# A stencil and adapter kernel: the order of the prologue's loads, its ghost matmuls and first copies

## The chip, the cores and the metric

One Trainium2 chip, one core of it. The time is device microseconds of one execution; the kernel before took 657.79 us (median of 3 runs, 657.69 to 658.38).

## The reference

For each of 32 images f (512x512, fp32) with its own dt and expert number:

```
df  = -(d/dx(A0 f) + d/dy(A1 f)) + 0.5 (d2/dx2(B0 f) + d2/dy2(B1 f) + d/dx d/dy(B2 f) + d/dy d/dx(B2 f))
x   = max(f + dt df, 0)                     # central differences, one-sided ones at the edges
h   = gelu(x down_W^T + down_b)             # 512 -> 128
h   = h expert_W[id]^T + expert_b[id] + domain_emb[id]      # h kept where id is out of range
out = layernorm(h up_W^T + up_b + x) * gamma + beta
```

## The kernel before

An image lies as 128 partitions x 4 rows (t) x 512 columns, so neighbours in x are the next t or the next partition and neighbours in y the next element. A stencil is a sum of terms, each image tile times a grid computed once: U and V (the neighbours in x, grids c_xp = B0 - A0 and c_xm = B0 + A0), Yp and Ym (neighbours in y), C (the centre, with the weights W from c_c), D (the cross term, a difference of Z = c_z u). PE adds them up in PSUM by transposes (with a shifted identity for U and V), which gives x transposed, as the down product wants it. An image goes in two halves (h) of 256 columns, each of two column groups (c) of 128. DVE forms Z, U, Ym and V, POOL forms D, C and Yp, and U + D is an accumulating DMA of POOL from the second half of the first image on. ScalarE scales f by dt into u_ps (PSUM, L419) and u (SBUF, L401), makes W (L429), copies x out of PSUM with ReLU (xT, L497), and does bias, gelu and the statistics of the norm. In body (L672) PE runs stencil half, up product of the image before, second half, up product, down product. Images 0 to 3 are unrolled, then a loop over pairs runs, then the last two.

Every engine has its own stream, written out by hand with semaphores; the order in a stream is the order in the code. The prologue does this:

- SP's queue (L182 to L198) loads the border rows of all images (rf, far_f), dt for each border row (dt2, four tiny loads), then seven 1 MB loads in a row: B0 (to c_c), A0 (to c_xm), image 0, B2 (to c_z), B1, A1 (to c_ym), image 1.
- ScalarE's queue (L362 to L377) loads down_W and up_W, the six row tables (4 rows of a grid at each end, L367), dt, six small vectors, the expert numbers and the expert weights (1 MB in pieces of 512 bytes).
- Ghosts: the one-sided edge formulas in x, for all images at once, are a row vector each, added later by two-column matmuls. DVE writes 26 selection entries (L697); PE multiplies the row tables by them: seven 512-column matmuls over 8 rows (L543, L544, L547, L550), the results in u_ps, y_ps and x_ps. DVE multiplies them by the border rows and adds up (row_ghosts, L740 to L766), with a wait (settle) after each dependent step. Only then does DVE form c_xp and c_xm (L789 to L796).
- Combined weights: for each of 16 experts PE multiplies expert_W by up_W (L570), ScalarE copies the result out (comb_rows, six groups, L446), SP stores the groups and later loads the row that an image needs. Two table rows are up_W itself.
- ScalarE's order after the bias terms: groups 0 and 1, u_ps and u of image 0, group 2, the scaling of c_z by 0.5 (L456), group 3, W, group 4, second half of u_ps, W, group 5. Then its body for image 0: u (L401), u_ps and W of image 1, and only behind these the copies xT of image 0.
- DVE's first_terms (L798) for the first half of image 0 follows the grids: U, V, Z, the edge of D, c_c, V - D, U + D (L820, since no DMA does it there), the y grids, Ym. c_dedge comes from POOL once both halves of c_z are scaled.

Of the kernel before, what the change touches and what calls it, by code (L numbers as in the profile page):

```python
# [5 lines left out]
def stencil_adapter_kernel(nc, x, dt_b, expert_id, A_grid, B_grid, down_W, down_b, up_W, up_b,  # L6
# [18 lines left out]
    NB, S, DD = x.shape  # L25
    A, E = down_b.shape[0], expert_b.shape[0]
# [20 lines left out]
    with ctx:  # L47
# [81 lines left out]
        names = ("u_sum yghost_ready w_ready c_done expert_in dt_in dt_ready rows_in vecs_zeroed sel_ready co_ps cz_ps cf_ps co_read cz_read cf_read staged_ready small_in gamma_ready ids_in border_in vecs_in zeroed seeded wide_ready down_in up_in "  # L129
# [50 lines left out]
        def _(sp):  # L180
# [8 lines left out]
            for q in range(4):  # L189
                sp.dma_start(dt2[NB * q:NB * q + NB, :], dt_b.rearrange("(b a) -> b a", a=1)).then_inc(s["border_in"], 16)  # L190
# [3 lines left out]
            sp.dma_start(f[:, 0, :, :], x_v[0]).then_inc(f_in[0], 16)  # L194
            sp.dma_start(c_z[:, :, :], grid_v[1][2]).then_inc(grid_in["B2"], 16)
# [62 lines left out]
        def _(pool):  # L258
            pool.memset(wide[:, :], 0.0).then_inc(s["seeded"], 1)
            for tile, value in ((minus_half, -0.5), (d_eps, DD * EPS), (one, 1.0), (ones8, 1.0)):  # L260
                pool.memset(tile[:, :], value).then_inc(s["seeded"], 1)
# [7 lines left out]

            for side in range(2):  # L270
# [89 lines left out]
        def _(act):  # L360

            act.dma_start(downN, down_W).then_inc(s["down_in"], 16)  # L362
            act.dma_start(upN.rearrange("p (c a) -> p c a", c=CB), up_W.rearrange("(c p) a -> p c a", p=P)).then_inc(s["up_in"], 16)
            for n, grid in enumerate((A_grid[0], B_grid[0], B_grid[2])):
                for side in range(2):
                    r0 = (0, S - 4)[side]
                    act.dma_start(grid_rows[4 * side:4 * side + 4, n, :], grid[r0:r0 + 4, :]).then_inc(s["rows_in"], 16)  # L367
            act.dma_start(dt_all[:, :], dt_b.partition_broadcast(P)).then_inc(s["dt_in"], 16)
# [7 lines left out]
            act.dma_start(idx_i[:, :], expert_id.rearrange("(a b) -> a b", a=1)).then_inc(s["ids_in"], 16)  # L376
            act.dma_start(expert, expert_W.rearrange("e p a -> p e a")).then_inc(s["expert_in"], 16)  # L377

            act.wait_ge(s["weights_t"], 1)
            act.activation(downT[:, :, :].rearrange("p c a -> p (c a)"), x_ps[0][:, :], ACT.Copy).then_inc(s["weights_ready"], 1)  # L380
            act.wait_ge(s["weights_t"], 2)
# [97 lines left out]
            def body(b, k):  # L479
# [11 lines left out]
                for c in range(CB):  # L491
# [6 lines left out]
                    if c == 1 and known(b):  # L498
# [4 lines left out]
                        statistics((b - 1) * 2, (2 * (k - 1)) % 4)  # L503
# [23 lines left out]
        def _(pe):  # L527

            pe.wait_ge(s["wide_ready"], 3)
            pe.wait_ge(s["down_in"], 16)  # L530
# [3 lines left out]
            pe.wait_ge(s["up_in"], 16)  # L534
            for c in range(CB):
                last = pe.transpose(x_ps[1][:, c * P:c * P + P], upN[:, c * P:c * P + P], ident)
            last.then_inc(s["weights_t"], 1)
# [3 lines left out]
            for r in range(2):  # L541
                bank = u_ps[:, :, :].rearrange("p t h -> p (t h)")[:, r * DD:r * DD + DD]
                pe.matmul(bank, sels[:, r, :], grid_rows[:, 0, :], start=True, stop=False)  # L543
                last = pe.matmul(bank, sels[:, 2 + r, :], grid_rows[:, 1, :], start=False, stop=True)  # L544
            last.then_inc(s["co_ps"], 1)
            for r in range(2):
                last = pe.matmul(y_ps[2 + r][:, :], sels[:, 4 + r, :], grid_rows[:, 2, :], start=True, stop=True)  # L547
            last.then_inc(s["cz_ps"], 1)
            pe.wait_ge(s["weights_ready"], 1)
            pe.matmul(x_ps[0][0:2 * NB, :], sels[:, 6, 0:2 * NB], grid_rows[:, 2, :], start=True, stop=True).then_inc(s["cf_ps"], 1)  # L550

            pe.wait_ge(s["vec_sum"], 1)
            pe.transpose(y_ps[1][:, 0:P], vec_a, ident).then_inc(s["vec_t"], 1)
            pe.wait_ge(s["weights_ready"], 2)
# [4 lines left out]


# [11 lines left out]
            def first_stencil():  # L572
# [5 lines left out]

                pe.wait_ge(s["cf_read"], 1)
# [104 lines left out]
        def _(dve):  # L684
            dve.memset(vec_a, 0.0).then_inc(s["vecs_zeroed"], 1)
            dve.memset(vec_b, 0.0).then_inc(s["vecs_zeroed"], 1)
            dve.memset(sels, 0.0).then_inc(s["zeroed"], 1)
# [8 lines left out]
            def select(n, p0, row, weight):  # L696
                return dve.tensor_scalar(sels[:, n, p0:p0 + NB], ones8[:, :], ident[0:8, row:row + 1], weight, ALU.mult, ALU.mult)  # L697

            for m in range(2):
                for r in range(2):  # L700
                    j = 2 * m + r
                    p0, p1 = 2 * NB * m, 2 * NB * m + NB
                    for n, first, last in ((0, 0.5 * GRAD[j], -0.5 * GRAD[3 - j]), (2, 0.5 * GRAD2[j], 0.5 * GRAD2[3 - j]),
                                           (4, 0.25 * GRAD[j], -0.25 * GRAD[3 - j])):
                        select(n + r, p0, j, first)
                        select(n + r, p1, 4 + j, last)

            select(6, 0, 7, -0.25)
            select(6, NB, 0, 0.25).then_inc(s["sel_ready"], 1)

# [6 lines left out]

            dve.wait_ge(s["ids_in"], 16)
            dve.tensor_scalar(idx_w[:, 0, :], idx_i[:, :], 0.0, float(E - 1), ALU.max, ALU.min).then_inc(s["idx_step"], 1)
            dve.tensor_scalar(idx_w[:, 1, :], idx_i[:, :], 0.0, float(KEEP0), ALU.is_lt, ALU.mult).then_inc(s["idx_step"], 1)  # L720
            dve.tensor_scalar(idx_w[:, 2, :], idx_i[:, :], float(E - 1), float(KEEPN - (E - 1)), ALU.is_gt, ALU.mult).then_inc(s["idx_step"], 1)
            dve.wait_ge(s["idx_step"], 3)
            dve.tensor_tensor(out=idx_w[:, 3, :], in0=idx_w[:, 0, :], in1=idx_w[:, 1, :], op=ALU.add).then_inc(s["idx_step"], 1)
            dve.wait_ge(s["idx_step"], 4)
            dve.tensor_tensor(out=rows[:, :], in0=idx_w[:, 3, :], in1=idx_w[:, 2, :], op=ALU.add).then_inc(s["rows_ready"], 1)

            def row_ghosts():
# [6 lines left out]
                def settle():  # L734
# [3 lines left out]
                dve.wait_ge(s["border_in"], 10 * 16)  # L738
# [7 lines left out]
                dve.tensor_tensor(out=far_z, in0=far_f, in1=x_ps[0][0:2 * NB, :], op=ALU.mult).then_inc(s["cf_read"], 1)  # L746
# [10 lines left out]
                for col, j1, j2, sign in ((0, 1, 2, 1.0), (DD - 1, DD - 2, DD - 3, -1.0)):  # L757
                    e = d[:, col:col + 1]
                    step(dve.tensor_scalar(e, z[:, col:col + 1], -sign * EDGE[0], None, ALU.mult))
                    settle()  # L760
                    for jj, wgt in ((j1, EDGE[1]), (j2, EDGE[2])):
                        step(dve.scalar_tensor_tensor(out=e, in0=z[:, jj:jj + 1], scalar=-sign * wgt, in1=e, op0=ALU.mult, op1=ALU.add))
                        settle()
# [23 lines left out]
            dve.wait_ge(grid_in["B0"], 16)  # L787
            dve.wait_ge(grid_in["A0"], 16)
            dve.tensor_tensor(out=c_xp[:, :, :], in0=c_c[:, :, :], in1=c_xm[:, :, :], op=ALU.subtract).then_inc(s["coef_ready"], 1)  # L789
            dve.wait_ge(s["coef_ready"], 1)  # L790

# [167 lines left out]
```

## Time and profile before

| what | value |
|---|---|
| median of 3 runs | 657.79 us |
| the profiled execution's own time | 658.21 us |
| its span (first to last instruction) | 656.4 us |
| PE busy | 619.6 us (94%) |
| DVE, ScalarE, POOL busy | 603.1, 542.8, 554.4 us |
| chain that ended last, share of PE | 89% |
| DMA from 10 to 26 us | 385 to 402 GB/s |
| DMA from 31 us on, as far as 46 | 226, 211 GB/s |
| granted PE clock 46 to 56, 56 to 60, 60 to 69.7 us | 0.77, 0.50, 0.50 |

Times are us from the span's start. In rows of the timeline "U<-u_ps,c_xp 128x1024 ... x1" means output, inputs, shape and count; the bracket is the idle time of the engine before it and what ended it. A merged row's first time is its start, the second its length. "ACTq" and "SPq" rows are DMA issues.

### The profile page before, as it was taken

How to read it: one execution, taken by the hardware profiler on the slowest of the kernel's cores; microseconds unless marked ns; L12 is line 12 of the kernel's file. 1: busy time of each engine (PE TensorE's matmuls, PEld its weight loads, DVE VectorE, ACT ScalarE, POOL GpSimd, SP SyncE). 2: the span in 40 equal slices, each digit the busy share in tenths (PEclk: the TensorE clock that was granted, in tenths of full speed). 3: DMA queues.
4: the chain of work that ended last, by engine and by line, in shares of the span. 5: the costliest groups of instructions: out<-in, count | busy, mean ns of one | idle time of the engine just before them, and what ended most of it. 6: DMA issues, size and time to landing. Idle time of an engine off the chain costs nothing.

```text
span 656.4 us, 12892 instructions
## 1 busy us (share of the span) xinstructions
PE 619.6 (94%) x3903; PEld 468.0 (71%) x3903; DVE 603.1 (92%) x909; ACT 542.8 (83%) x992; POOL 554.4 (84%) x484
## 2 busy tenths in 40 slices
PE   5873799999999999999999999999999999999994
PEld 2333578777778777887777777778877777777782
DVE  4769689999999999999999999999999999999975
ACT  1273588999999999999999999999999999999964
POOL 1035789999999999999999999999999999999961
PEclk9996799999999999999999999999999999999998
DMA  9854555777666666667776666666677766666452
GB/s 268 321 213 121 150 125 157 202 209 209 176 179 192 188 176 168 192 188 204 208 208 171 184 188 186 178 166 193 188 208 208 208 167 184 188 184 181 100 182 96
DMA packets 32881, 121.65 MB, mean 185 GB/s; under 512 B 3809, under 2 KB 4360, under 8 KB 28128
## 3 DMA queue, kind: packets, MB, share of 16 engines
q1 hardware_dynamic: 22320, 86.75, 35.4%
q0 software_dynamic: 9072, 33.03, 29.0%
q10 hardware_dynamic: 1472, 1.66, 0.9%
q8 instruction: 8, 0.13, 0.1%
q14 instruction: 9, 0.07, 0.0%
HBM read 50.09 MB, written 38.31 MB: 135 GB/s over the span
## 4 chain that ended last, share of the span: by engine, by line
PE 89%; DVE 4%; DMA 3%; ACT 2%; ACTq 1%; issue 1%; POOL 0%; DVEq 0%; POOLq 0%
PE x_ps L625 44%; PE x_ps L669 17%; PE y_ps L659 17%; PE y_ps L661 8%; DMA g<-in_L_cond_expert_W_dram 3%; PE x_ps L637 2%; PE y_ps L570 1%; DVE c_ym L785 1%; DVE c_yp L779 0%; DVE c_c L775 0%; ACT u_ps L419 0%; DVE c_yghost L822 0%; ACTq L367 0%; DVE g L911 0%; ACT u L401 0%
## 5 line engine op out<-in xcount | busy, mean ns | idle before, releaser
L335 POOL TENSOR_TENSOR C<-f,W 128x1024 f32<-128x1024 f32 x63 | 159.5, 2532 | 4.9 <-ACT W L429 0.8
L342 POOL TENSOR_TENSOR Yp<-u,c_yp 128x1020 f32<-128x1020 f32 (+1 forms) x63 | 149.6, 2375 | 0.0
L659 PE MATMUL y_ps<-comb,hT 128*128 128x512 f32 x256 | 131.0, 593 | 0.8 <-ACT hT L518 0.8
L669 PE MATMUL x_ps<-xT,downT 128*128 128x512 f32 x256 | 115.2, 593 | 0.7 <-ACT xT L497 0.7
L419 ACT ACTIVATE u_ps<-f,dt_u 128x1024 f32<-128x1024 f32 x64 | 71.4, 1116 | 51.0 <-DVE V L872 43.1
L661 PEld LDWEIGHTS y_ps<-wide,xbT 128*128 128x128 f32 x512 | 64.0, 140 | 67.5 <-issue 67.5
L896 DVE SCALAR_TENSOR_TENSOR y_ps<-y_ps,neg_mean,gamma 128x512 f32<-128x512 f32 x128 | 90.2, 751 | 4.6 <-ACT spent L476 4.6
L911 DVE SCALAR_TENSOR_TENSOR g<-y_ps,rstd,beta 128x512 f32<-128x512 f32 x128 | 89.7, 742 | 1.4 <-POOL rstd L349 1.2
L847 DVE TENSOR_TENSOR Z<-u_ps,c_z 128x1024 f32<-128x1024 f32 x63 | 77.2, 1225 | 13.8 <-ACT u_ps L419 10.0
L476 ACT ACTIVATE spent<-y_ps,neg_mean 128x512 f32<-128x512 f32 x128 | 86.9, 692 | 0.0
L625 PE MATMUL x_ps<-wide,Ym 128*128 128x128 f32 x504 | 76.5, 274 | 9.9 <-ACT xT L497 9.9
L872 DVE TENSOR_TENSOR V<-u_ps,D 128x1024 f32<-128x1024 f32 x63 | 77.2, 1225 | 8.4
L429 ACT ACTIVATE W<-c_c,one,dt_w 128x1024 f32<-128x1024 f32 x64 | 79.0, 1235 | 2.0 <-DVE c_c L775 1.9
L625 PE MATMUL x_ps<-wide,U 128*128 128x128 f32 x504 | 80.4, 282 | 0.0
L497 ACT ACTIVATE xT<-x_ps 128x512 f32<-128x512 f32 x128 | 71.6, 609 | 10.2 <-PE x_ps L625 10.2
L515 ACT ACTIVATE xbT<-xT,comb 128x512 f32<-128x512 f32 x124 | 78.9, 707 | 0.7 <-PE y_ps L661 0.7
L669 PEld LDWEIGHTS x_ps<-xT,downT 128*128 128x128 f32 x256 | 46.1, 190 | 46.8 <-issue 45.9
L625 PEld LDWEIGHTS x_ps<-wide,Ym 128*128 128x128 f32 x504 | 60.4, 141 | 26.6 <-issue 26.6
L472 ACT ACTIVATE spent<-y_ps 128x512 f32<-128x512 f32 x128 | 74.3, 587 | 4.9 <-PE y_ps L661 4.9
L868 DVE TENSOR_TENSOR u_ps<-u_ps,c_xm 128x1024 f32<-128x1024 f32 x63 | 77.7, 1233 | 0.0
L661 PE MATMUL y_ps<-wide,xbT 128*128 128x128 f32 x512 | 76.8, 272 | 0.0
L855 DVE TENSOR_TENSOR U<-u_ps,c_xp 128x1024 f32<-128x1024 f32 x63 | 76.6, 1215 | 0.0
(143 smaller groups left out, 1248.2 us busy)
## 6 DMA issues: line engine op xcount, KB each, us to landing
f<-in_x_dram SPq DMA_DIRECT2D x32, 1024.0 KB, 4.9
out_dram<-g SPq DMA_DIRECT2D x64, 512.0 KB, 3.0
U<-D POOLq DMA_DIRECT2D x63, 512.0 KB, 5.1
comb<-comb_dram SPq DMA_DIRECT2D x32, 258.0 KB, 4.3
comb_dram<-staged SPq DMA_DIRECT2D x1, 1032.0 KB, 4.2
c_c<-in_L_cond_B_grid_dram SPq DMA_DIRECT2D x1, 1024.0 KB, 7.3
c_xm<-in_L_cond_A_grid_dram SPq DMA_DIRECT2D x1, 1024.0 KB, 10.0
c_z<-in_L_cond_B_grid_dram SPq DMA_DIRECT2D x1, 1024.0 KB, 16.1
```

What stands on the lines that cost most here:

```text
L335: pool.tensor_tensor(out=C[:, h, :, :], in0=f[:, k, :, J], in1=W[:, :, :], op=ALU.mult).then_inc(s["c_done"], 1)
L342: pool.tensor_tensor(out=Yp[:, h, :, 0:n], in0=u[:, k, :, lo:lo + n], in1=c_yp[:, :, lo:lo + n], op=ALU.mult).then_inc(s["y_done"], 1)
L429: act.activation(W[:, :, :], c_c[:, :, H * h:H * h + H], ACT.Identity, bias=one[:, :], scale=column(dt_w[h], b)).then_inc(s["w_ready"], 1)
L476: act.activation(spent[:, j, :], y_ps[2 * (n % 2) + j][:, :], ACT.Square, bias=neg_mean[:, n, j:j + 1], accum_out=squares[:, n, j:j + 1]). ...
L515: act.activation(xbT[:, c, :], xT[:, c, :], ACT.Identity, bias=comb[:, k, DD + c:DD + c + 1]).then_inc(s["xb_ready"], 1)
L625: return pe.matmul(bank[:, t_out * P:t_out * P + P], term, place, start=start, stop=stop, is_transpose=True, skip_group_check=True)
L659: pe.matmul(y_ps[t][:, :], hT[:, t * P:t * P + P], comb[:, k, 0:DD], start=True, stop=False, skip_group_check=True)
L661: last = pe.matmul(y_ps[t][:, c * P:c * P + P], xbT[:, c, t * P:t * P + P], ident, start=False, stop=(c == CB - 1), is_transpose=True, ski ...
L669: last = pe.matmul(x_ps[(CB + k) % 2][:, :], downT[:, c, :], xT[:, c, :], start=(c == 0), stop=(c == CB - 1))
L868: dve.tensor_tensor(out=u_ps[:, :, :], in0=u_ps[:, :, :], in1=c_xm[:, :, J], op=ALU.mult).then_inc(s["xm_done"], 1)
L896: dve.scalar_tensor_tensor(out=y, in0=y, scalar=neg_mean[:, n, j:j + 1], in1=gamma[:, :], op0=ALU.add, op1=ALU.mult).then_inc(s["g_done"], 1)
L911: last = dve.scalar_tensor_tensor(out=g[:, n, j, :], in0=y_ps[2 * (n % 2) + j][:, :], scalar=rstd[:, n, j:j + 1], in1=beta[:, :], op0=ALU. ...
```

## The change

- ScalarE's queue: the row tables first (behind a memset of their tile by DVE), then up_W, the six vectors, down_W last. dt, dt2 and the expert numbers are issued by POOL; the expert weights by SP behind image 0.
- The three grids' row tables lie at partitions 0, 32 and 64 of one 72-partition tile, so one matmul adds two grids: five for seven. up_W is transposed and copied before down_W.
- DVE forms c_xp between the first and second ghost product and c_xm before the far one; the chains for the two edge columns are interleaved; the expert row arithmetic goes to the end of first_terms.
- ScalarE: downT, u_ps and u of image 0 come ahead of table group 0; c_z follows group 0; group 3 follows W.
- U + D of the first half is not formed; PE transposes U and D one after the other into the sum.
- Body of image 0 on ScalarE: the first two copies xT, then u_ps, u and W of image 1.

```diff
 # SP
-            for q in range(4):
-                sp.dma_start(dt2[...], dt_b...).then_inc(s["border_in"], 16)
             sp.dma_start(c_c...B0); sp.dma_start(c_xm...A0); sp.dma_start(f[:, 0, :, :], x_v[0])
+            sp.dma_start(expert, expert_W.rearrange("e p a -> p e a")).then_inc(s["expert_in"], 16)
             sp.dma_start(c_z...B2) ...
 # POOL, behind the affine_selects
+            pool.dma_start(dt_all[:, :], dt_b.partition_broadcast(P)).then_inc(s["dt_in"], 16)
+            for q in range(4):
+                pool.dma_start(dt2[NB * q:NB * q + NB, :], dt_b...).then_inc(s["dt2_in"], 16)
+            pool.dma_start(idx_i[:, :], expert_id...).then_inc(s["ids_in"], 16)
 # ScalarE
-            act.dma_start(downN, down_W)...; act.dma_start(upN..., up_W...)
+            act.wait_ge(s["rows_zeroed"], 1)
             for n, grid in enumerate((A_grid[0], B_grid[0], B_grid[2])):
                 for side in range(2):
-                    act.dma_start(grid_rows[4 * side:4 * side + 4, n, :], grid[r0:r0 + 4, :])
-            act.dma_start(dt_all[:, :], ...)
+                    r0, p0 = (0, S - 4)[side], 32 * n + 4 * side
+                    act.dma_start(grid_rows[p0:p0 + 4, :], grid[r0:r0 + 4, :]).then_inc(s["rows_in"], 16)
+            act.dma_start(upN...)
             ... six vectors ...
-            act.dma_start(idx_i...); act.dma_start(expert...)
+            act.dma_start(downN, down_W).then_inc(s["down_in"], 16)
...
-            act.wait_ge(s["bias_ready"], CB)
-            for n in range(2):
-                comb_rows(n)
+            act.wait_ge(s["weights_t"], 2)
+            act.activation(downT..., x_ps[0][:, :], ACT.Copy).then_inc(s["weights_ready"], 1)
             scale_half(0, 0, 0)
             scale_by_dt(0, 0)
-            comb_rows(2)
+            act.wait_ge(s["bias_ready"], CB)
+            comb_rows(0)
             act.wait_ge(grid_in["B2"], 16)
             ... c_z halves ...
-            comb_rows(3)
+            comb_rows(1)
+            comb_rows(2)
             act.wait_ge(s["seeded"], 5)
             centre_weights(0, 0, 0)
+            comb_rows(3)
             comb_rows(4)
...
-                if isinstance(b, int) and b == 0:
-                    scale_by_dt(1, 1)
-                    scale_half(1, 1, 0)
-                    centre_weights(1, 1, 0)
...
-                    if c == 1 and known(b):
+                    if c == 1:
                         if not last:
                             scale_half(b + 1, 1 - k, 0)
                             scale_by_dt(b + 1, 1 - k)
                             centre_weights(b + 1, 1 - k, 0)
-                        statistics((b - 1) * 2, (2 * (k - 1)) % 4)
+                        if known(b):
+                            statistics((b - 1) * 2, (2 * (k - 1)) % 4)
 # PE: tables, up, tables, far, vectors, bias terms, down
+            for r in range(2):
+                last = pe.matmul(bank, sels[:, r, :], grid_rows, start=True, stop=True)      # A0 and B0 in one
...
-                pe.wait_ge(s["u_sum"], 1)
                 for c in range(2):
-                    for t in range(T):
-                        add(c, U[:, 0, t, :], (t - 1) % T, shift_up if t == 0 else ident)
+                    for term in (U, D):
+                        for t in range(T):
+                            add(c, term[:, 0, t, :], (t - 1) % T, shift_up if t == 0 else ident)
 # DVE
+            dve.memset(grid_rows, 0.0).then_inc(s["rows_zeroed"], 1)
...
                 dve.tensor_tensor(out=ra0, in0=rf, in1=u_ps..., op=ALU.mult).then_inc(s["co_read"], 1)
+                plus_grid()
                 dve.wait_ge(s["cz_ps"], 1)
                 ... two products with y_ps ...
+                minus_grid()
                 dve.wait_ge(s["cf_ps"], 1)
...
+            def plus_grid():     # waits for B0 and A0, c_xp = c_c - c_xm, zeroes its first row
+            def minus_grid():    # c_xm = c_c + c_xm, masks its last row
...
-                dve.tensor_tensor(out=U[:, 0, :, :], in0=U[:, 0, :, :], in1=D[:, 0, :, :], op=ALU.add).then_inc(s["u_sum"], 1)
...
                 centre_grid(1)
+                expert_rows()    # the five small idx_w / rows instructions, moved
```

## Rows read from the trace of the kernel before

**Rows 1.** Chain of waits in order of time, prologue: start us, us, what.
```profile
7.25 18.97 DMA g<-in_L_cond_expert_W_dram
```

**Rows 2.** Busy time by engine in two stretches, granted PE clock, DMA share, GB/s.
```profile
69.70:75.00 5.30, 5.28 (x26) 5.30 (x27) 4.57 (x6) 0.78 (x2) 5.17 (x4) 0.50 0.43 161
200.00:400.00 200.00, 200.00 (x1334) 155.20 (x1332) 195.46 (x288) 182.16 (x336) 190.62 (x156) 1.00 0.68 188
```

**Rows 3.** PE in order of time: start us, us, operation, idle before it.
```profile
9.86 2.07 PE L543 MATMUL u_ps<-D,Z 8*128 8x512 f32 x2 [1.77 <-DMA D<-in_L_cond_B_grid_dram]
...
26.35 11.90 PE L570 MATMUL y_ps<-upT,g 128*128 128x512 f32 x22 [1.27 <-DMA g<-in_L_cond_expert_W_dram]
...
69.72 1.08 PE L625 MATMUL x_ps<-wide,Ym 128*128 128x128 f32 x4 [9.92 <-ACT xT L497]
```

**Rows 4.** DVE in order of time, 12 to 34 us, same columns.
```profile
12.93 0.29 DVE L716 TENSOR_TENSOR V<-V 128x128 f32<-128x128 f32 x1 [2.38 <-DMA V<-in_L_cond_down_b_dram]
13.31 0.17 DVE L719 TENSOR_SCALAR idx_w<-idx_i 1x32 f32<-1x32 int32 x1
...
17.15 1.22 DVE L740 TENSOR_TENSOR xT<-xT,u_ps 128x1024 f32<-128x1024 f32 x1 [3.07 <-PE u_ps L544]
20.49 0.69 DVE L743 TENSOR_TENSOR C<-xT,y_ps 128x512 f32<-128x512 f32 x1 [2.12 <-PE y_ps L547]
...
22.39 0.68 DVE L746 TENSOR_TENSOR spent<-spent,x_ps 64x512 f32<-64x512 f32 x1 [0.61 <-PE x_ps L550]
...
33.08 0.49 DVE L796 TENSOR_SCALAR c_xm<-c_xm,mask 128x512 f32<-128x512 f32 x1
```

**Rows 5.** DMA issues in order of time, SP's queue and ScalarE's.
```profile
2.65 1.36 ACTq L367 DMA_DIRECT2D D<-in_L_cond_B_grid_dram  x4
...
6.32 0.28 ACTq L375 DMA_DIRECT2D V<-in_L_cond_down_b_dram  x1
...
3.56 1.82 SPq L190 DMA_DIRECT2D dt<-in_condB_dt_dram  x4
...
5.90 0.43 SPq L193 DMA_DIRECT2D c_xm<-in_L_cond_A_grid_dram  x1
```

**Rows 6.** DMA issues by line, first 90 us: count, KB, us from issue to landing.
```profile
c_xm<-in_L_cond_A_grid_dram SPq DMA_DIRECT2D x1, 1024.0 KB, 10.0
```

**Rows 7.** ScalarE in order of time.
```profile
32.28 0.60 ACT L446 ACTIVATE staged<-y_ps 128x512 f32<-128x512 f32 x1 [0.26 <-PE y_ps L570]
...
39.83 2.02 ACT L456 ACTIVATE c_z<-c_z 128x1028 f32<-128x1028 f32 x2
```

**Rows 8.** DVE in order of time, 40 to 67 us.
```profile
40.94 1.23 DVE L805 TENSOR_TENSOR Z<-u_ps,c_z 128x1024 f32<-128x1024 f32 x1 [1.98 <-ACT c_z L456]
...
42.56 2.64 DVE L775 TENSOR_TENSOR c_c<-c_c,g 128x1024 f32<-128x1024 f32 x1
...
46.36 1.21 DVE L820 TENSOR_TENSOR U<-U,D 128x1024 f32<-128x1024 f32 x1
47.50 2.34 DVE L822 TENSOR_TENSOR c_yghost<-c_ym,w_edge 128x32 f32<-128x32 f32 x1
...
51.08 3.40 DVE L785 TENSOR_TENSOR c_ym<-c_ym,g 128x1024 f32<-128x1024 f32 x1
...
54.72 1.21 DVE L828 TENSOR_TENSOR Ym<-u_ps,c_ym 128x1020 f32<-128x1020 f32 x1
...
57.24 1.23 DVE L847 TENSOR_TENSOR Z<-u_ps,c_z 128x1024 f32<-128x1024 f32 x1
...
65.49 1.23 DVE L872 TENSOR_TENSOR V<-u_ps,D 128x1024 f32<-128x1024 f32 x1
```

**Rows 9.** POOL in order of time.
```profile
46.62 3.17 POOL L290 TENSOR_TENSOR C<-f,W 128x1024 f32<-128x1024 f32 x1 [2.50 <-ACT W L429]
51.06 2.35 POOL L292 TENSOR_TENSOR Yp<-u,c_yp 128x1024 f32<-128x1024 f32 x1 [1.27 <-DVE c_yp L779]
...
62.84 1.07 POOL L325 DMA_DIRECT2D U<-D  x1
```

More of the change, by code:

```diff
@@ L259, in _ @@
             pool.memset(wide[:, :], 0.0).then_inc(s["seeded"], 1)
-            for tile, value in ((minus_half, -0.5), (d_eps, DD * EPS), (one, 1.0), (ones8, 1.0)):
+            for tile, value in ((minus_half, -0.5), (d_eps, DD * EPS), (one, 1.0), (ones, 1.0)):
                 pool.memset(tile[:, :], value).then_inc(s["seeded"], 1)
@@ L529, in _ @@
             pe.wait_ge(s["wide_ready"], 3)
+            pe.wait_ge(s["rows_in"], 96)
+            pe.wait_ge(s["sel_ready"], 1)
+            for r in range(2):
+                bank = u_ps[:, :, :].rearrange("p t h -> p (t h)")[:, r * DD:r * DD + DD]
+                last = pe.matmul(bank, sels[:, r, :], grid_rows, start=True, stop=True)
+            last.then_inc(s["co_ps"], 1)
+            pe.wait_ge(s["up_in"], 16)
+            for c in range(CB):
+                last = pe.transpose(x_ps[1][:, c * P:c * P + P], upN[:, c * P:c * P + P], ident)
+            last.then_inc(s["weights_t"], 1)
+            for r in range(2):
+                last = pe.matmul(y_ps[2 + r][:, :], sels[:, 2 + r, :], grid_rows, start=True, stop=True)
+            last.then_inc(s["cz_ps"], 1)
+            pe.wait_ge(s["weights_ready"], 1)
+            pe.matmul(x_ps[1][0:2 * NB, :], sels[:, 4, 0:2 * NB], grid_rows, start=True, stop=True).then_inc(s["cf_ps"], 1)
+            pe.wait_ge(s["vec_sum"], 1)
+            pe.transpose(y_ps[1][:, 0:P], vec_a, ident).then_inc(s["vec_t"], 1)
+            pe.wait_ge(s["vec_ready"], 1)
+            for c in range(CB):
+                last = pe.matmul(y_ps[0][:, c * P:c * P + ROWS], upT[:, c * P:c * P + P], vecT[:, 0:ROWS], start=True, stop=True)
+            last.then_inc(s["bias_ps"], 1)
             pe.wait_ge(s["down_in"], 16)
@@ L533, in _ @@
             last.then_inc(s["weights_t"], 1)
[L534 to L537, printed above, removed]
-            pe.wait_ge(s["rows_in"], 96)
-            pe.wait_ge(s["sel_ready"], 1)
[L541 to L554, printed above, removed]
-            pe.wait_ge(s["vec_ready"], 1)
-            for c in range(CB):
-                last = pe.matmul(y_ps[0][:, c * P:c * P + ROWS], upT[:, c * P:c * P + P], vecT[:, 0:ROWS], start=True, stop=True)
-            last.then_inc(s["bias_ps"], 1)
             pe.wait_ge(s["bias_ready"], CB)
@@ L694, in _, with select @@
             dve.wait_ge(s["zeroed"], 1)
-            def select(n, p0, row, weight):
-                return dve.tensor_scalar(sels[:, n, p0:p0 + NB], ones8[:, :], ident[0:8, row:row + 1], weight, ALU.mult, ALU.mult)
+            def select(n, p0, grid, row, weight):
+                K = slice(32 * grid, 32 * grid + 8)
+                k = 32 * grid + row
+                return dve.tensor_scalar(sels[K, n, p0:p0 + NB], ones[K, :], ident[K, k:k + 1], weight, ALU.mult, ALU.mult)
             for m in range(2):
@@ L702, in _ @@
                     p0, p1 = 2 * NB * m, 2 * NB * m + NB
[L703 to L709, printed above, removed]
+                    for n, grid, first, last in ((0, 0, 0.5 * GRAD[j], -0.5 * GRAD[3 - j]), (0, 1, 0.5 * GRAD2[j], 0.5 * GRAD2[3 - j]),
+                                                 (2, 2, 0.25 * GRAD[j], -0.25 * GRAD[3 - j])):
+                        select(n + r, p0, grid, j, first)
+                        select(n + r, p1, grid, 4 + j, last)
+            select(4, 0, 2, 7, -0.25)
+            select(4, NB, 2, 0, 0.25).then_inc(s["sel_ready"], 1)
             dve.wait_ge(s["dt_in"], 16)
@@ L756, in row_ghosts @@
                 step(dve.tensor_tensor(out=d[:, 1:DD - 1], in0=z[:, 0:DD - 2], in1=z[:, 2:DD], op=ALU.subtract))
[L757 to L759 removed]
+                ends = ((0, 1, 2, 1.0), (DD - 1, DD - 2, DD - 3, -1.0))
+                for col, j1, j2, sign in ends:
+                    step(dve.tensor_scalar(d[:, col:col + 1], z[:, col:col + 1], -sign * EDGE[0], None, ALU.mult))
+                for n in (1, 2):
                     settle()
[L761 to L763 removed]
+                    for end in ends:
+                        e = d[:, end[0]:end[0] + 1]
+                        step(dve.scalar_tensor_tensor(out=e, in0=z[:, end[n]:end[n] + 1], scalar=-end[3] * EDGE[n], in1=e, op0=ALU.mult, op1=ALU.add))
+                settle()
                 step(dve.tensor_tensor(out=total, in0=a, in1=d, op=ALU.add))
                 settle()
+                dve.wait_ge(s["dt2_in"], 64)
                 dve.tensor_scalar(ghosts[:, :], total, dt2[:, :], None, ALU.mult).then_inc(s["ghosts_ready"], 1)
+            def plus_grid():
+                dve.wait_ge(grid_in["B0"], 16)
+                dve.wait_ge(grid_in["A0"], 16)
+                dve.tensor_tensor(out=c_xp[:, :, :], in0=c_c[:, :, :], in1=c_xm[:, :, :], op=ALU.subtract).then_inc(s["coef_ready"], 1)
+                dve.wait_ge(s["coef_ready"], 1)
+                dve.memset(c_xp[0:1, 0, :], 0.0).then_inc(s["coef_ready"], 1)
+            def minus_grid():
+                dve.tensor_tensor(out=c_xm[:, :, :], in0=c_c[:, :, :], in1=c_xm[:, :, :], op=ALU.add).then_inc(s["coef_ready"], 1)
+                dve.wait_ge(s["coef_ready"], 3)
+                dve.wait_ge(s["picks_ready"], 2)
+                dve.tensor_scalar(c_xm[:, T - 1, :], c_xm[:, T - 1, :], mask[:, :], None, ALU.mult).then_inc(s["coef_ready"], 1)
             row_ghosts()
@@ L785, in column_grids @@
                 dve.tensor_tensor(out=c_ym[:, :, J], in0=c_ym[:, :, J], in1=B1s[:, :, J], op=ALU.add).then_inc(s["coef_ready"], 1)
[L787 to L790, printed above, removed]
-            dve.memset(c_xp[0:1, 0, :], 0.0).then_inc(s["coef_ready"], 1)
-            dve.tensor_tensor(out=c_xm[:, :, :], in0=c_c[:, :, :], in1=c_xm[:, :, :], op=ALU.add).then_inc(s["coef_ready"], 1)
-            dve.wait_ge(s["coef_ready"], 3)
-            dve.wait_ge(s["picks_ready"], 2)
-            dve.tensor_scalar(c_xm[:, T - 1, :], c_xm[:, T - 1, :], mask[:, :], None, ALU.mult).then_inc(s["coef_ready"], 1)
             def first_terms():
                 dve.wait_ge(s["coef_ready"], 4)
+                dve.wait_ge(s["weights_t"], 2)
+                dve.wait_ge(s["vec_t"], 1)
                 dve.wait_ge(s["u_ps_ready"], 1)
```

48 lines of the change are left out of this document (21 added, 27 removed).

## Prediction

> **What bounds the kernel now.** I read the busy time by engine in stretches first. Over 200 us in the middle PE is busy all of the time, 200.00 of 200.00, while DVE has 195.46, POOL 190.62 and ScalarE 182.16 [rows 2]: the loop is PE's, and PE waits for nobody there. So whatever brings PE sooner to its first unbroken work (stencil of image 0, second half, at 69.72 [rows 3]) moves the end by the same time, as long as the loop is unchanged, which it is for every image but the first. Then I followed the chain of waits from 69.72 back, and the engines in order of time. PE at 69.72 had been idle 9.92 us for ScalarE's copies xT [rows 3]. These stood in ScalarE's order behind u_ps of image 1, which waits for DVE's V at L872; V ended at 65.49 + 1.23 = 66.72 [rows 8]. V ends a DVE chain that is nearly unbroken from c_c at 42.56 [rows 8]. That had waited for c_z, which ScalarE scaled at 39.83 [rows 7] behind three groups of table rows, and those behind the expert weights, 18.97 us on their way [rows 1]. DVE alone would not have been ready much sooner: its ghost rows waited 3.07, 2.12 and 0.61 us for PE [rows 4].
>
> **First part: when DVE can start on the two x grids.** The ghost sum needs the row tables, the six small vectors and x's border. The last vector is issued at 6.32 [rows 5] and the sum waiting for all six ran at 12.93 [rows 4]. ScalarE's queue starts about 0.9 later, since it waits for a memset of DVE (at about 1.6, an estimate), but it leaves out the down weights and dt ahead of the vectors, so their issue ends where it did. The first product, L740, then starts near 13.2 and takes 1.22 [rows 4]: 14.4. Behind it now stands c_xp, which needs both x grids. The later one was issued at 5.90 [rows 5] and took 10.0 [rows 6]: 15.9. Four dt loads of 1.82 together leave SP's queue ahead of it [rows 5], so 14.0 if only the issue counts and 15.9 if the transfers ahead are the limit; the expert bytes no longer run beside it. I take 14.6. Bounds for the start of c_xp: 14.0 to 15.9.
>
> **Second part: DVE's work up to U.** From L740 at 17.15 to the end of L796 at 33.57 are 16.42 us; less the two idle times inside, 2.12 and 0.61, that is 13.7 of work [rows 4]. The same instructions run after the change, in another order: plus_grid and minus_grid stand where DVE waited for PE. Less L740 itself (1.22), and less some 0.3 since the two edge columns now share their three waits (six waits become three), 12.2 remain: 14.6 + 12.2 = 26.8. U and V are each as long as Z, about 1.2 from start to start [rows 8], so Z starts at 29.2, and c_c 1.62 later, as in 40.94 to 42.56: 30.8. Before it was 42.56. Gain 11.8.
>
> **Does ScalarE keep up?** PE's row-table matmuls: DVE was released at 17.15 after four from 9.86, at 20.49 after six, at 22.39 after seven [rows 3, 4], 1.8 us each. Five instead of seven, as the first two grids now sit at different partitions of one operand. The tables are issued last near 3.7 [rows 5] and were used at 9.86 behind two large weights; now they lead the queue. Landing at 7.0 (about the shortest way, 3.3 after the issue, an estimate) to 9.8; I take 8.0. Then 5 x 1.8 and four transposes of up (1.1, as four 128-column ones at 69.72 [rows 3]) end at 18.1. From the seventh matmul to the first expert matmul were 22.39 to 26.35 [rows 3, 4], with the bias terms between; the weights' landing ended that wait. The same 3.9 gives 22.0. The expert weights must be there: behind three 1 MB loads instead of beside all of them I expect them at 21 to 22. The down transposes fit in PE's wait for the bias copies. The fourth table copy started 32.28 - 26.35 = 5.93 after the first expert matmul [rows 3, 7]; u_ps, u and downT (some 3.7 on ScalarE) fit before it. So 27.9, end 28.4, then c_z's two halves, 2.0 [rows 7], end 30.3, and the small product c_dedge and its reduction come due at 30.5 in DVE's order. ScalarE and DVE tie: every microsecond that tables or expert weights come later than assumed is lost from the gain nearly in full. Bounds for c_c from this side: nothing lost (tables at 7.0) to 1.7 lost (tables at 9.8).
>
> **Third part: U + D leaves DVE.** It took from 46.36 to 47.50, 1.14 [rows 8]. PE does eight more transposes instead (about 1 us at full clock, 2 at half); PE idles for several us before Ym is ready, so they cost nothing unless PE's expert matmuls end 3 us later than I have. What comes next is not simply 1.14 earlier, since DVE and POOL exclude each other on tensors in SBUF: c_yghost, 128x32, took 2.34 and ended with POOL's C at 49.8; c_ym took 3.40 beside Yp, 1.2 of it after Yp's end [rows 8, 9]. Whoever goes first, c_yp, C, c_ym and Yp add up in a row, 1.15 + 2.35 + 1.15 + 2.35 = 7.0, from 46.5 to 53.5 on the old clock of times, then 0.2 and Ym's 1.2: 55.0 against 55.93 [rows 8]. Gain 0.95; bounds 0.8 to 1.14. Expert_rows, five instructions of 0.17 [rows 4], comes in before the Z at 57.24 [rows 8], where nothing hides it: they stood in a wait for PE before. Cost 0.7. Net gain 0.3; it can hardly be below 0.
>
> **Fourth part: copies ahead of u.** ScalarE now copies the first two columns of x as soon as PE has them (about 59.8 on the old clock, while DVE is still busy), so the wait for V at 66.72 is PE's own: 69.72 - 66.75 = 3.0 gained. Late next is u of image 1, which moves behind u_ps (2.0 like c_z's pair [rows 7]); POOL's first column and D of image 1 start about 1 us later; V of image 1 needs that D, and PE needs that V only after the rest of image 0's stencil and the down product, so this is covered. PE needs U + D of the first image by its fourth group: issued at 62.84 [rows 9], some 5 us to land, and PE comes to it at 66.75 + 2.9 = 69.6. Free. That stretch ran at a granted clock of 0.50, 1.2 GHz, for 5.3 us [rows 2], after 9.92 us idle; idle is about 7.5 now, and I keep the same clock.
>
> **The queues that were passed.** POOL issues six small loads ahead of its w_edge memsets, about 1.07 each if like the one at 62.84 [rows 9], end near 9; its memsets are not needed until c_dedge. dt arrives 4.5 to 6.4 after its issue (my estimate from POOL's accumulating transfers): 9, before the vectors. On SP c_z, the second and third grids and image 1 are issued with the expert weights ahead; total bytes are the same, c_z is needed at 28.4 against some 24, A1 at 34.
>
> The price of the POOL loads is a place for the notes. In the Trainium skill, page "SBUF — State Buffer", section "SBUF: two separate sides", a load issued by POOL has its descriptors written by POOL, which is locked out while DVE runs a two-port operation. By that rule each of the six could wait for DVE in turn, the four loads of dt2 for c_xp and c_xm among others, and the result would be some 1.5 us later. No row of this kernel has a load issued by POOL in that stretch.
>
> **Sum.** 11.8 + 0.3 + 3.0 = 15.1 us. The profiled execution took 658.21 (span 656.4): 643.1. The median before, 657.79, is 0.4 below it: 642.7.
>
> **Rivals.**
> (a) The expert weights or tables come late. For: rows 1 shows weights that took 18.97 in small pieces; behind f they hold up all after them. If they took 8 us by themselves they would land near 25.5, the fourth copy end at 32, c_z at 33.9, c_c at 34.5: gain 15.1 - 3.7 = 11.4, 646.3. Against: the DMA kept some 380 GB/s and more in the stretch in which these weights ran beside the grids (the table of the profile above). Chance 0.18.
> (b) POOL's dt2 late by the lock: ghosts 1.5 later, 644.2. Against: the operations on 8 partitions are short and leave gaps. 0.06.
> (c) Better: PE's shorter idle leaves it at 2.4 GHz for the first 5.3 us [rows 2], half of that saved, 2.6: 640.1. Against: the shorter pause ahead of Ym's transposes was also followed by 0.50 (56 to 60 us in the table of the profile above). 0.09.
> (d) Slower: image 1 enters the loop with u late, POOL's D and its accumulating transfer stay behind, and PE waits in each image. 30 images: from 0.5 us each it eats the 15 us, at 0.7 the time is 643 + 21 = 664. Against: DVE and POOL have 4.5 and 9.4 us spare in 200 [rows 2] and later images wait for PE's own results, so a lag dies out. 0.04.
> (e) The change does not do what it says, because V's chain has another start (A0's grid, or c_z held by its own load): no gain beyond 1 us. 0.03.
>
> **Numbers.** The forecast holds 0.60. Its own range is 641.5 (tables early, c_xp at 14.0, ScalarE ahead) to 645; with (a), (b) and (c) 639.8 to 647.5. A change of 0.2%, 1.3 us, is about what repeated runs tell from none. Faster 0.93, same 0.03, slower 0.04.
>
> **What would show it.** c_c (L775's instruction) near 30.8 and the expert matmuls from 22; c_xp before the second product and DVE idle under 3 us between 13 and 33; no U + D on DVE; PE's first unbroken work at about 54.7 (69.7 - 15.1), less than 0.3 after V; middle 200 us still full on PE. Wrong if DVE waits for c_z or u_ps after 26.8, if c_xp waits for a grid beyond 16, or if PE has gaps after 60.

## The result, and the profile after

The changed kernel takes 649.78 us (median of 4 runs, 648.70 to 650.18) against 658.07 (4 runs, 657.69 to 658.38): ratio 0.9872, 95% interval 0.9855 to 0.9889, a gain of 8.3 us where 15.1 was forecast. The profiled execution took 648.70 with a span of 646.9; it stands 9.5 below the profiled one of before and is the fastest of its four. Against the forecast the profiled execution is 5.6 us late (643.1) and the median 7.1 (642.7); the traces below account for the 5.6, and the rest is the distance of this execution from its median.

The chain of waits of the changed kernel, in order of time (start us, us, what), shows where the prologue now starts:

```profile
3.97 14.19 DMA U<-in_L_cond_up_W_dram
...
18.20 1.12 PE x_ps L539 x4
...
59.88 2.82 PE x_ps L622 x12
```

The 18.97 us of the expert weights [rows 1] are gone from it, but the 256 KB of up_W have taken their place with 14.19. Before, the same load, issued at 1.19, took 5.7. PE's second half of image 0 starts at 59.88 against 69.72 [rows 3]: 9.8 earlier, where 54.7 had been forecast (15.0 earlier). DVE of the changed kernel in order of time (start us, us, operation, idle before):

```profile
18.83 0.29 DVE L716 TENSOR_TENSOR V<-V 128x128 f32<-128x128 f32 x1 [10.09 <-DMA V<-in_L_cond_down_b_dram]
19.04 1.21 DVE L731 TENSOR_TENSOR xT<-xT,u_ps 128x1024 f32<-128x1024 f32 x1
20.17 2.28 DVE L767 TENSOR_TENSOR c_xp<-c_c,c_xm 128x2048 f32<-128x2048 f32 x1
...
32.08 1.22 DVE L804 TENSOR_TENSOR U<-u_ps,c_xp 128x1024 f32<-128x1024 f32 x1
...
34.90 1.22 DVE L807 TENSOR_TENSOR Z<-u_ps,c_z 128x1024 f32<-128x1024 f32 x1 [0.47 <-ACT c_z L457]
...
36.53 2.63 DVE L785 TENSOR_TENSOR c_c<-c_c,g 128x1024 f32<-128x1024 f32 x1
...
40.32 0.18 DVE L822 TENSOR_TENSOR c_yghost<-c_ym,w_edge 128x32 f32<-128x32 f32 x1
40.43 1.22 DVE L789 TENSOR_TENSOR c_yp<-g,c_ym 128x1028 f32<-128x1028 f32 x1
41.75 3.19 DVE L795 TENSOR_TENSOR c_ym<-c_ym,g 128x1024 f32<-128x1024 f32 x1
44.87 2.35 DVE L824 TENSOR_TENSOR c_yghost<-c_yghost,yg_part 128x32 f32<-128x32 f32 x1
...
47.35 1.21 DVE L828 TENSOR_TENSOR Ym<-u_ps,c_ym 128x1020 f32<-128x1020 f32 x1
...
50.38 1.21 DVE L858 TENSOR_TENSOR Z<-u_ps,c_z 128x1024 f32<-128x1024 f32 x1
```

DVE sits idle for 10.09 us until the sixth small vector has landed, at 18.8 instead of 12.9 [rows 4]. From c_xp on DVE runs as forecast, but 5.6 us late: c_xp at 20.17 for 14.6, U 11.9 behind it (12.2 forecast), c_c at 36.53 for 30.8. PE's path is late too, by up_W itself, and PE's expert matmuls with it:

```profile
28.23 15.36 PE L565 MATMUL y_ps<-upT,g 128*128 128x512 f32 x32
```

They start at 28.23 where 22 had been forecast. ScalarE's c_z hangs on them, and with the 0.47 us that DVE waited for it this second path ended last. The queues in order of time, ScalarE's (ACTq) and then SP's (SPq):

```profile
3.97 0.44 ACTq L372 DMA_DIRECT2D U<-in_L_cond_up_W_dram  x1
...
7.28 0.30 ACTq L379 DMA_DIRECT2D V<-in_L_cond_down_b_dram  x1
...
3.96 0.44 SPq L193 DMA_DIRECT2D c_xm<-in_L_cond_A_grid_dram  x1
...
5.19 1.34 SPq L195 DMA_DIRECT2D g<-in_L_cond_expert_W_dram  x1
6.58 9.51 SPq L196 DMA_DIRECT2D c_z<-in_L_cond_B_grid_dram  x1
```

Two things can be seen. up_W and the vectors are issued from 3.97 to 7.28, all behind the first two grids (c_c at 3.50, c_xm at 3.96), where before up_W was issued at 1.19 and four of the six vectors ahead of c_xm's 5.90 [rows 5]. And SP needs 9.51 us to issue the load behind the expert weights. The number of packets of each queue in one microsecond tells what goes on (kind: packets, MB, share of 16 engines). q1 is SP's queue, q10 ScalarE's and q0 POOL's. First the changed kernel from 10 to 11 us:

```profile
q1 hardware_dynamic: 50, 0.38, 90.1%
q10 hardware_dynamic: 53, 0.03, 9.0%
q0 software_dynamic: 48, 0.00, 2.7%
```

and the kernel before from 5 to 6 us, when up_W ran there:

```profile
q10 hardware_dynamic: 263, 0.13, 65.1%
q1 hardware_dynamic: 43, 0.15, 62.6%
```

In the changed kernel the packets of the queues are nearly equal in number, 50, 53 and 48, though one queue moves 0.38 MB with them and the other two 0.03 and next to nothing. ScalarE's 512-byte packets come at 53 in a microsecond against 263. The counts of before are not equal because SP's queue was nearly quiet in the first half of that microsecond (5 packets beside 204 of ScalarE's) and at work in the second (38 beside 59).

### The profile page after: what moved, and what is told of

The parts are those of the page before. It is cut to its first block, busy times and chain, and to the rows that moved or that the text cites. A ratio compares the mean times of both kernels' runs of the same rounds, so it can differ in the third digit from the quotient of the medians.

```text
span 646.9 us, 12899 instructions
## 1 busy us (share of the span) xinstructions
PE 611.6 (95%) x3907; PEld 463.8 (72%) x3907; DVE 602.8 (93%) x909; ACT 542.3 (84%) x991; POOL 559.0 (86%) x490
## 4 chain that ended last, share of the span: by engine, by line
POOL 61%; issue 20%; PE 9%; DVE 4%; DMA 2%; ACT 2%; POOLq 1%; ACTq 0%; DVEq 0%
POOL Yp L347 20%; POOL C L340 12%; POOL D L321 9%; POOL D L323 8%; POOL U L330 5%; PE x_ps L622 4%; POOL var_eps L352 3%; POOL rstd L354 3%; DMA U<-in_L_cond_up_W_dram 2%; PE x_ps L666 2%; PE y_ps L656 1%; POOL Ym L337 1%; POOL Z L316 1%; DVE c_ym L795 1%; ACT u L402 1%
```

## The experiments

Theory T, formed on these rows: where both queues have work, the DMA engines take their packets in turn, so each of up_W's 512 packets of 512 bytes pays for a packet of a grid; the vectors stand behind them. Rival R: the 2048 pieces of the expert weights, now on SP's queue, which needed 9.51 us for its next issue, hold up what ScalarE issues. Line numbers below are each kernel's own.

**up_first: up_W first on ScalarE's queue.**

```diff
+            act.dma_start(upN..., up_W...).then_inc(s["up_in"], 16)
             act.wait_ge(s["rows_zeroed"], 1)
             ... row tables ...
-            act.dma_start(upN..., up_W...).then_inc(s["up_in"], 16)
```

> The changed kernel with one load moved: up_W is issued first on ScalarE's queue (at about 0.7 us, as before the change), the row tables and the six vectors behind it. Theory T (the loads of ScalarE's queue and of SP's queue share the DMA engines packet by packet, so up_W's 512 pieces of 512 bytes, now issued at 3.97 among the grids, each pay for a grid packet): up_W lands near 6, the vectors by 13, the first ghost product starts near 13.3 instead of 19.0, and the time falls by 5 us, to 643.5 to 645.5. Rival R (the expert weights' many pieces on SP's queue, whose next issue took 9.5 us, hold up everything that ScalarE issues later): up_W lands early, but the vectors still come at 17 to 19, the first product stays at 18 to 19, and the time stays at 649 to 650.

Measured: 642.78 (642.27 to 643.30) against 657.41, ratio 0.9780 (0.9767 to 0.9794). up_W took 4.6 from its issue at 0.72. DVE of this kernel in order of time:

```profile
12.70 0.29 DVE L716 TENSOR_TENSOR V<-V 128x128 f32<-128x128 f32 x1 [3.52 <-DMA V<-in_L_cond_down_b_dram]
12.90 1.21 DVE L731 TENSOR_TENSOR xT<-xT,u_ps 128x1024 f32<-128x1024 f32 x1
14.68 2.29 DVE L767 TENSOR_TENSOR c_xp<-c_c,c_xm 128x2048 f32<-128x2048 f32 x1 [0.56 <-DMA c_xm<-in_L_cond_A_grid_dram]
...
26.59 1.22 DVE L804 TENSOR_TENSOR U<-u_ps,c_xp 128x1024 f32<-128x1024 f32 x1
...
30.27 2.84 DVE L785 TENSOR_TENSOR c_c<-c_c,g 128x1024 f32<-128x1024 f32 x1
```

These are the forecast's times within 0.5 us (c_xp 14.6, U 26.8, c_c 30.8), and with one load moved back the time is the forecast's too (642.7). The expert weights stayed on SP's queue, and its next issue took 10.87 us here, yet the vectors came at 12.7: R falls. The time is a little below what T had named, 643.5.

**expert_act: the expert weights back on ScalarE's queue, behind down_W; all else as changed.**

```diff
-            sp.dma_start(expert, expert_W...).then_inc(s["expert_in"], 16)
 ...
             act.dma_start(downN, down_W).then_inc(s["down_in"], 16)
+            act.dma_start(expert, expert_W...).then_inc(s["expert_in"], 16)
```

> The changed kernel with the expert weights back on ScalarE's queue, behind down_W. Theory T: up_W still alternates with the grids, so it and the vectors land at 17 to 19 as in the changed kernel, and the expert weights, 2048 pieces behind them, land later than 28; time 650 to 656. Rival R: with the expert weights off SP's queue its issues don't block, up_W lands by 11 and the vectors by 13, and the time is 644 to 647 unless the expert weights come late.

Measured: 652.93, ratio 0.9931 (0.9917 to 0.9944). up_W lands later still, 16.7 after its issue (20.7), and the vectors come at 23.7. SP's issues no longer block (1.67 for c_z). The reason shows in the packets from 16 to 17 us of this kernel:

```profile
q1 hardware_dynamic: 49, 0.39, 93.5%
q10 hardware_dynamic: 49, 0.02, 8.4%
```

and from 16 to 17 us of the changed kernel:

```profile
q1 hardware_dynamic: 113, 0.23, 82.5%
q10 hardware_dynamic: 109, 0.06, 25.2%
```

There SP's queue was already at the expert weights' small packets, and ScalarE's small ones came through twice as fast. Moving the expert weights to SP had thus helped up_W rather than hurt it, by 3.2 us of the time (649.8 to 652.9) or, by the two ratios, 3.9.

**up_2k: up_W in 128 pieces of 2048 bytes, in its late place.**

```diff
-            act.dma_start(upN.rearrange("p (c a) -> p c a", c=CB), up_W.rearrange("(c p) a -> p c a", p=P))
+            act.dma_start(upN, up_W.rearrange("(p c) a -> p (c a)", c=CB))
 ...
-            act.activation(upT[:, :], x_ps[1][:, :], ACT.Copy)
+            act.activation(upT[:, :].rearrange("p (q c) -> p c q", c=CB), x_ps[1][:, :].rearrange("p (c q) -> p c q", c=CB), ACT.Copy)
```

> The changed kernel with up_W loaded as 128 pieces of 2048 bytes instead of 512 pieces of 512 bytes (same bytes, same place in the queue; ScalarE's copy of its transpose puts the columns back in order). Theory T (number of packets counts): from about 9 us, 8 packets per engine instead of 32, so up_W lands near 12 and the vectors by 13; first ghost product near 13.5; time 644 to 646. A rival that bytes or the place in the queue decide: landing stays at 17 to 18 and the time at 649 to 650.

Measured: 645.19, ratio 0.9817 (0.9804 to 0.9830). up_W took 9.4 for 14.2 and landed at 13.4; the vectors came at 16.6, later than the 13 expected. The time is within the expected 644 to 646 all the same. Same bytes, same place, a quarter of the pieces, and the packets still alternate one for one (from 10 to 11 us of this kernel):

```profile
q1 hardware_dynamic: 42, 0.33, 77.4%
q10 hardware_dynamic: 45, 0.09, 23.6%
```

**hold_grids and vecs_first**, to tell up_W's late start from its slow way, and the vectors' from up_W's.

```diff
# hold_grids
+            sp.wait_ge(s["up_in"], 16)
             sp.dma_start(c_c[:, :, :], grid_v[1][0]).then_inc(grid_in["B0"], 16)
# vecs_first
-            act.dma_start(upN...)          # ahead of the six vectors
+            act.dma_start(upN...)          # behind them, ahead of down_W
```

> The changed kernel; SP's queue waits for up_W's landing before it issues the seven 1 MB loads and the expert weights. Open: up_W was issued at 3.97 and its first packets ran only near 9, five us later, in the changed kernel. Theory T alone (packets alternate): without grid packets 512 pieces take about 2 us as before the change; if the late start was the grids' doing too, up_W lands near 8 (issue + 4), else (a start delay of its own) near 11. Vectors 2 us behind. The grids come 4 to 7 us later, A0 near 17.5 to 20.5, so the time stays within 646 to 650 and is no gain on up_first. Rival R (the expert weights' pieces are the cause): same landing as above, so this run tells only start from alternation.

> The changed kernel with the six vectors (39 pieces) ahead of up_W (512 pieces) on ScalarE's queue. Theory T: the vectors no longer wait for 512 alternations and land by 12; up_W still lands at 18 or a little later, PE's ghost products behind it and the rest of the chain stay late, DVE waits for the second product near 22: first ghost product at about 12.5, time 648 to 650. If instead each small load pays a fixed delay, the vectors still land after 16.

Measured, hold_grids: 643.33, ratio 0.9782 (0.9764 to 0.9799). up_W, issued at 3.97, took 4.1; its packets from 6 to 7 us:

```profile
q10 hardware_dynamic: 366, 0.19, 64.3%
q0 software_dynamic: 65, 0.00, 3.5%
q1 hardware_dynamic: 7, 0.00, 2.6%
```

So the late start was the doing of SP's bulk loads too: packets ran from 6 us, where in the changed kernel nearly none came from 4 to 9. This run holds back image 0 and the expert weights along with the grids; in expert_act, without the expert weights on that queue, the packets started near 9 as well. Which step between issue and first packet makes a load of one queue wait for those of the other, no run told. The surprise is the price: the grids are issued 4.6 us later (8.07 for 3.50), but c_xp starts at 15.80, 1.1 behind up_first, as A0's grid took 7.2 from its issue for 9.5 in the changed kernel. It landed at 15.7, where I had expected 17.5 to 20.5 and a time no better than 646; by the ratios the run is level with up_first (0.9782 and 0.9780).

vecs_first: 650.36, ratio 0.9880 (0.9863 to 0.9898). The vectors' sum ran at 13.16 (12 expected) and the first product at 13.93, delayed by the row tables at 10.07; up_W landed at 20.1, and DVE then waited 6.71 for the second product. The six vectors were late only for what stood ahead of them, and up_W alone is enough for the loss.

**copies_only: the fourth part alone, on the kernel before.**

```diff
-                if isinstance(b, int) and b == 0:
-                    scale_by_dt(1, 1); scale_half(1, 1, 0); centre_weights(1, 1, 0)
 ...
-                    if c == 1 and known(b):
+                    if c == 1:
```

> The kernel before with the fourth part of the change alone: in the body of image 0 the first two copies of x come ahead of u_ps, u and W of image 1. Expected from the profile of before: PE starts the second half of image 0 at V's end, 66.75 instead of 69.72, and all of it stays: 3.0 us less, 655.1 (654.6 to 655.6). Rival: u of image 1 comes later, and POOL's or DVE's work behind it gives part of it back: 656 to 658.

Measured: 655.06 against 657.41, ratio 0.9960 (0.9946 to 0.9974), which is 1.7 to 3.6 us. PE in order of time:

```profile
66.74 1.12 PE L622 MATMUL x_ps<-wide,Ym 128*128 128x128 f32 x4 [6.97 <-DVE V L869]
```

2.98 before 69.72 [rows 3], as forecast. The medians differ by 2.4, somewhat less, with 3.0 inside their interval. POOL's D of image 1 came 0.9 later, and PE's work did not wait for it.

**more_pe, ud_dve, rows_gap: the other terms, on up_first.**

```diff
# more_pe: behind the far matmul
+            for r in range(2):
+                pe.matmul(x_ps[0][:, :], sels[:, r, :], grid_rows, start=True, stop=True)
# ud_dve: behind V - D; PE then transposes U alone
+                dve.tensor_tensor(out=U[:, 0, :, :], in0=U[:, 0, :, :], in1=D[:, 0, :, :], op=ALU.add)
# rows_gap: from the end of first_terms to ahead of plus_grid
+                expert_rows()
```

> The kernel up_first with two 512-column ghost matmuls more, written to an unused bank behind the far matmul (seven in all, as before the change). The prediction's tie: ScalarE's c_z and DVE's U, V, Z come due together, so 3.6 us more on PE move c_z, c_dedge and all behind it by about 3.2 us: c_c from 30.3 to 33.5, time 646 against 642.8. Rival: PE's warmer clock or a slack of ScalarE hides them: no more than 1 us.

> The kernel up_first with U + D of the first half back on DVE (the third part undone; PE transposes U alone). Expected from the exclusive use of SBUF by DVE and POOL: the sum takes 1.14 on DVE, 0.95 of it arrives at the second half's u_ps: 0.95 us slower than up_first. Rival: since c_yghost waits for POOL's C again as before, up to 1.2; or nothing if PE's eight more transposes had cost as much.

> The kernel up_first (up_W issued first) with expert_rows, five small DVE instructions, between the first ghost product and c_xp, where DVE waited 0.56 us for A0's grid, instead of ahead of the Z of the second half. The prediction's price for them in the old place is 0.7 us: expected 0.5 us less than up_first (0.7 less what the gap doesn't hide, 0.2), Z of the second half 0.5 earlier; time ratio to before 0.9772 against 0.978. If the place cost nothing: equal to up_first.

more_pe: 646.45, ratio 0.9818 (0.9805 to 0.9832), which is 3.7 more than up_first's 642.78. The kernel before took 0.7 more beside this run than beside up_first (658.12 and 657.41), so 3.0 is as good a reading. DVE of more_pe in order of time:

```profile
27.20 1.22 DVE L806 TENSOR_TENSOR U<-u_ps,c_xp 128x1024 f32<-128x1024 f32 x1 [0.43 <-ACT u_ps L420]
...
32.44 1.22 DVE L809 TENSOR_TENSOR Z<-u_ps,c_z 128x1024 f32<-128x1024 f32 x1 [2.89 <-ACT c_z L457]
...
34.07 2.64 DVE L787 TENSOR_TENSOR c_c<-c_c,g 128x1024 f32<-128x1024 f32 x1
```

c_c moved by 3.8, from 30.27 to 34.07, and the two waits, 0.43 and 2.89, are 3.3 of it. PE's first unbroken work moved by 3.6, from 53.84 to 57.43. The tie of ScalarE and DVE is real, and two ghost matmuls less are worth 3 to 3.8 us once the loads are early.

ud_dve: 644.35, ratio 0.9789 (0.9776 to 0.9803) against 0.9780, so the times alone don't separate the two. Its DVE in order of time:

```profile
31.30 2.64 DVE L786 TENSOR_TENSOR c_c<-c_c,g 128x1024 f32<-128x1024 f32 x1
...
35.10 1.21 DVE L823 TENSOR_TENSOR U<-U,D 128x1024 f32<-128x1024 f32 x1
36.24 2.34 DVE L825 TENSOR_TENSOR c_yghost<-c_ym,w_edge 128x32 f32<-128x32 f32 x1
...
43.46 1.21 DVE L831 TENSOR_TENSOR Ym<-u_ps,c_ym 128x1020 f32<-128x1020 f32 x1
```

From c_c to Ym are 12.16 us, as before the change (54.72 - 42.56 [rows 8]), where up_first has 11.03 (30.27 to 41.30): the third part is worth 1.1. The other 1.0 by which its c_c is late is not the edit's: ScalarE waited 0.54 and 0.26 us for the third and fourth table copies' matmuls, which it did not in up_first, though PE began the expert matmuls at 21.98 and 21.84. One of these takes 1061 ns at first and 592 ns later; in up_first all that started after 24 us were of the fast kind, in ud_dve those from 24 to 26 us still took 1061. The granted clock reads 1.00 in both, and what sets the moment no run told.

rows_gap: 642.44, ratio 0.9764 (0.9750 to 0.9777) against 0.9780. c_c to the second half's Z is 13.56 us (30.53 to 44.09), in up_first 14.06 (to 44.33): 0.5 saved there, 0.3 lost ahead of c_xp (14.95 for 14.68). 0.2 to 0.3 net instead of the 0.5 expected, within what the times can tell. A0's grid landed at 13.6 here and at 14.6 in up_first, though both kernels issue it alike at 4.03: a landing is not fixed to better than 1 us.

**best: rows_gap with the two far_f loads behind A0's grid**, an attempt at a faster one.

```diff
-            ... far_f loads ...      # ahead of c_c
+            ... far_f loads ...      # behind c_xm, semaphore far_in, awaited ahead of the far product
```

> The kernel rows_gap with the two loads of far_f issued behind A0's grid on SP's queue (with a semaphore of their own), so B0 and A0 are issued 0.95 us earlier. Expected: A0 lands up to 0.9 us sooner, near 13.8, below the end of the first ghost product at 14.1, so c_xp starts at 14.1 or, with expert_rows ahead, 14.8; 0.1 to 0.5 us less than rows_gap, about 641.9. Rival: the grids' packets come among those of the six vectors sooner, so the vectors land later than 12.7 and nothing is gained.

Measured: 643.98, ratio 0.9790 (0.9777 to 0.9804): slower than rows_gap, and the name did not come true. The row tables were used at 10.01 for 8.52, the vectors' sum ran at 13.61 for 12.93, c_xp started at 15.70, and DVE waited 1.29 more for c_z. The rival written down with it is what happened: grids issued earlier are ahead of the small loads that PE and DVE wait for first. A0's grid itself, issued at 3.10, landed at 15.5 for 13.6, which is not explained. The lowest ratios are those of rows_gap, up_first and hold_grids (0.9764, 0.9780, 0.9782), and their intervals overlap.

## Why the prediction was wrong

**The step that failed** is in the first part: "leaves out the down weights and dt ahead of the vectors, so their issue ended where it did", and from it a first product near 13.2. The last vector was issued at 7.28 instead of 6.32 [rows 5], which did not matter by itself: in hold_grids it was issued at 7.50 and the sum ran at 9.20. What decided was that I took the landing from the issue. I counted up_W as landed by the time PE reached it (10 to 12 us) without a term of its own, though it had moved from the front of the queue to behind the issue of two grids. It landed at 18.2 and the vectors at 18.8, 5.6 us beyond the 13.2. The 5.6 arrive in full: end 648.7 for 643.1 in the profiled executions. up_first takes the late landing away and ends at the forecast: 642.78 for 642.7, and 642.27 for 643.1 profiled. Some luck is in how close that is, as its expert matmuls changed to their fast kind early (ud_dve did not, and its c_c came 1.0 later). Rival (a) named late tables or expert weights; the tables were used at 8.57 (8.0 forecast, with a lower bound of 7.0 that no row gave; they were issued last at 3.62, so took 4.9) and the expert weights landed at 20.9 (21 to 22 forecast). It had neither right, and the range, drawn from it, ended at 647.5.

In the Trainium skill, page "DMA: Bandwidth & Descriptors", section "Queues, rings and completion order", each DMA engine goes round the queue rows that have work and takes one packet of a row before it turns to the next, a packet there being typically some 9 to 17 descriptors. The counts of 50 and 53 and of 49 and 49 agree with taking turns; whether the packets that the profile counts are those of the Trainium skill, no run here shows.

The trace of before held the sign. I had seen the expert weights take 18.97 us beside the grids and called it a property of small pieces. Here is the kernel before from 14 to 15 us:

```profile
q1 hardware_dynamic: 44, 0.29, 79.5%
q10 hardware_dynamic: 43, 0.09, 23.4%
```

The counts are equal there too. 0.09 MB in 43 packets are 2 KB each, so the expert weights travelled as some 512 packets, though the code names 2048 pieces of 512 bytes. At this pace 512 packets take 12 us, the larger part of the 18.97. The same sum gives up_W's way: 512 packets of 512 bytes at some 50 in a microsecond are 10 us, against the 9 from 9.1 to 18.2 that it ran. The other 5 of its 14.19 lie ahead of its first packet, and for these the runs show only that they shrink to 2 when SP's loads are held back.

**The terms that held.** A0's grid landed at 13.5 (forecast 14.6, bounds 14.0 to 15.9, so a little below them); with up_W early it was 14.6, and c_xp followed at 14.68. DVE's work from c_xp to U: 11.9, forecast 12.2. The tie with ScalarE: 0.47 us of waiting for c_z after, none in up_first, and 3.3 us of waiting for 3.6 of PE's work in more_pe. The third part: 0.95 forecast with bounds to 1.14; c_c to Ym shrank by 1.34 in the changed kernel, beyond the bound, and by 1.13 in up_first. c_yghost now takes 0.18 and c_yp goes before POOL's C, while the other small product waits behind Yp (2.35), as 2.34 did before [rows 8]. Expert_rows: 0.7 forecast, and 0.70 from their first instruction to the Z behind them (49.68 to 50.38); moving them saved 0.5. The fourth part: 3.0 forecast, 2.98 at PE's start, and PE's next part ran at a granted clock of 0.51 for 5.3 us as it had at 0.50 [rows 2], so rival (c) did not come here; in up_first the half clock lasted some 4.1 us (0.50 from 53.8 to 57.9, 0.58 from 53.8 to 59.1). Rival (b) did not come: dt landed 5.2 after its issue at 2.62, the four dt2 loads took 2.00 us to issue together, and DVE had no wait at the ghosts. Nor did rival (d): the middle 200 us are PE's in full, 200.00 of 200.00, as before.

## What to carry to other kernels

Issue a small load that the first matmul or vector product waits for before the bulk loads of any queue, not only ahead in its own (up_first: 6 to 7 us here). Count its packets, not its bytes, and read their size in the profile (MB by packets), as the pieces in the code can be smaller. Beside a queue of large packets each one costs a large packet's turn, so make them fewer (2048 bytes for 512 saved 4.6 us here, 3.6 by the ratios) or hold the bulk back for a moment (hold_grids delayed it by 4.6 us and lost 1.1 of DVE's start against the best order). When a load is moved, give its landing a term of its own, by the packets of the other queues that will then be in flight.

## What the runs showed that I had not expected

SP's issue of the load behind the expert weights took 9.51 us (10.87 in up_first, 1.67 without them ahead); it was harmless as c_z still landed at 23.4. Between 5 and 7 us the DMA engines of the changed kernel moved little, q1 at 14% and 35%, though three 1 MB loads had been issued by 4.9: the first large packets ran some 3 us after the issue. And the four or five executions of one kernel with a changed prologue spread by 0.8 to 1.7 us (648.70 to 650.18 for the changed one), about as the kernel before does (656.88 to 658.65). The moment at which the expert matmuls turn fast, which moved c_c by 1.0 between up_first and ud_dve, and the landing of A0's grid, which differed by 1.0 between up_first and rows_gap, are places where part of it can come from, though no run separated it.
